# Routed expert tiles: each of the two transposes of the activated rows put alone between two products of the last gate/up chunk

### What is the reference?

```python
sorted_x = xf[tok]                                   # rows gathered by expert
g = jax.lax.ragged_dot(sorted_x, gate_w, group_sizes)    # C=512 -> H=256
u = jax.lax.ragged_dot(sorted_x, up_w, group_sizes)
h = jax.nn.silu(g) * u
o = jax.lax.ragged_dot(h, down_w, group_sizes)           # H=256 -> C=512
o = o * w.reshape(-1)[order][:, None]
routed = jnp.zeros_like(xf).at[tok].add(o)
```

### What was edited?

`turn_h` now issues one transpose at a call. The two calls are made inside `gate_up`, in the last of the four chunks: one transpose before its first product and one before its second. The wait on `dve_gu` moves with the first, the signal `pe_ht` with the second. After the gate/up products only the four transposes of x stand ahead of the down products. At the end of the kernel the two transposes of the last tile stand together, as before.

```diff
-                def gate_up(j, u, place):
+                def gate_up(j, u, place, early):
 
                     pe.wait_ge(dve_x, j + 1)
                     for k in range(KC):
                         for a, b in ((0, 0), (0, 1), (1, 0)):
+                            if k == KC - 1 and early and (a, b) != (1, 0):
+                                turn_h(j - 1, (u - 1) % UN, b)
                             last = nc.tensor.matmul(b_gu[u % 2][:], xp[a][:, u % 2, k, :],
                                                     wgu[b][:, bass.ds(place, 1), k, :].rearrange("p a n -> p (a n)"),
                                                     start=(k == 0 and a == b == 0), stop=(k == KC - 1 and a == 1))
                     last.then_inc(pe_gu, 1)
 
-                def turn_h(j, u):
-
-                    pe.wait_ge(dve_gu, j + 1)
-                    for k in range(KH):
-                        last = nc.tensor.transpose(b_h[u % 2][:, k * P:(k + 1) * P], hf[:, u % 2, k * P:(k + 1) * P], ident[:])
-                    last.then_inc(pe_ht, 1)
+                def turn_h(j, u, k):
+
+                    if k == 0:
+                        pe.wait_ge(dve_gu, j + 1)
+                    one = nc.tensor.transpose(b_h[u % 2][:, k * P:(k + 1) * P], hf[:, u % 2, k * P:(k + 1) * P], ident[:])
+                    if k == KH - 1:
+                        one.then_inc(pe_ht, 1)
...
-                    gate_up(j, u, place)
+                    gate_up(j, u, place, not isinstance(j, int) or j >= 1)
                     turn_x(j + 2, (u + 2) % UN, g + 1 if u >= UN - 2 else g)
-                    if not isinstance(j, int) or j >= 1:
-                        turn_h(j - 1, (u - 1) % UN)
                     if not isinstance(j, int) or j >= 2:
                         down(j - 2, (u - 2) % UN, turn.place(u - 2))
```

More of the change, by code:

```diff
@@ L1281, in _ @@
                 end = UN * last_turn + UN - 1
-                turn_h(end, UN - 1)
+                for k in range(KH):
+                    turn_h(end, UN - 1, k)
                 down(UN * last_turn + UN - 2, UN - 2, field(pe, UN * last_turn + UN - 2, 1, E) & (RING - 1))
```

### Where does the old version spend its time?

The page is one execution under the profiler, slowest core; times in us unless marked ns, Lnnn a source line. Parts: engine busy times, 40 slices in busy tenths (PEclk is TensorE's granted clock), DMA queues, the critical chain, the costliest instruction groups (busy, mean ns, idle before and its releaser), DMA issues.

```text
span 3922.7 us, 92670 instructions
## 1 busy us (share of the span) xinstructions
PE 3834.2 (98%) x19160; PEld 3179.8 (81%) x19161; DVE 1691.2 (43%) x4076; ACT 1507.8 (38%) x3339; POOL 1921.1 (49%) x1598
## 2 busy tenths in 40 slices
PE   6999999999999969999999999999999999999998
PEld 5888888888888858888888888888888888888886
DVE  4655555555555633333333333333333333333343
ACT  3222222222222224444444444444444444444444
POOL 1353343333343425555555555555555555555554
PEclk7999999999999989999999999999999999999999
DMA  5121121121122136666666676667676666777766
GB/s 183 44 66 44 44 59 51 49 60 44 50 61 44 33 88 113 113 139 120 113 144 115 114 144 113 143 115 145 113 144 113 144 144 113 145 144 145 146 144 128
DMA packets 296940, 409.20 MB, mean 104 GB/s; under 512 B 116137, under 2 KB 151345, under 8 KB 296817
## 3 DMA queue, kind: packets, MB, share of 16 engines
q0 software_dynamic: 135872, 280.60, 38.2%
q1 hardware_dynamic: 160946, 127.03, 12.3%
HBM read 228.29 MB, written 179.19 MB: 104 GB/s over the span
## 4 chain that ended last, share of the span: by engine, by line
PE 62%; issue 1%; DVE 0%; ACT 0%; ACTq 0%; DVEq 0%; SPq 0%; DMA 0%; POOL 0%; POOLq 0%
PE bank L1232 36%; PE bank L1250 18%; PE bank L1223 4%; PE bank L1241 3%; DVE w_dn_l L30 0%; ACTq L1068 0%; SPq L1068 0%; ACT w_dn_h L1320 0%; DVEq L1079 0%; DMA trow<-tile_table 0%; ACT w_gu_h L1320 0%; ACT x_h L1294 0%; DVE turns L1444 0%; DVE w_gu_l L30 0%; ACTq L1320 0%
## 5 line engine op out<-in xcount | busy, mean ns | idle before, releaser
L1185 POOL DMA_INDIRECT out_dram<-o_rows,to_row x532 | 862.0, 1620 | 930.6 <-issue 750.2
L425 POOL DMA_INDIRECT slot_list<-ent,pos x512 | 504.5, 985 | 822.3 <-PE bank L451 377.0
L1398 DVE TENSOR_TENSOR e_hf<-bank,e_sg 128x256 f32<-128x256 f32 x532 | 225.6, 424 | 1554.6 <-ACT e_sg L1300 1162.6
L1232 PE MATMUL bank<-w_gu_h,x_h 128*128 x2128 | 831.5, 391 | 10.1 <-DVE x_l L30 5.1
L1232 PE MATMUL bank<-w_gu_h,x_l 128*128 x2128 | 830.9, 390 | 0.0
L1232 PE MATMUL bank<-w_gu_l,x_h 128*128 x2128 | 828.9, 390 | 0.0
L1169 POOL DMA_INDIRECT x_rows<-y_rows,from_row x536 | 535.5, 999 | 213.3 <-issue 129.2
L1300 ACT ACTIVATE e_sg<-bank 128x256 f32<-128x256 f32 x532 | 204.4, 384 | 833.5 <-PE bank L1232 831.8
L1232 PEld LDWEIGHTS bank<-w_gu_h,x_h 128*128 128x128 f32 x2128 | 399.9, 188 | 102.1 <-issue 18.9
L1232 PEld LDWEIGHTS bank<-w_gu_h,x_l 128*128 128x128 f32 x2128 | 400.1, 188 | 83.5
L1232 PEld LDWEIGHTS bank<-w_gu_l,x_h 128*128 128x128 f32 x2128 | 400.0, 188 | 82.3
(11 more groups left out here) (244 smaller groups left out, 5988.9 us busy)
## 6 DMA issues: line engine op xcount, KB each, us to landing
xin<-in_x_dram SPq DMA_DIRECT2D x16, 1024.0 KB, 5.8
y_rows<-yrow SPq DMA_DIRECT2D x64, 256.0 KB, 3.1
stage_d<-in_x_dram SPq DMA_DIRECT2D x16, 1024.0 KB
out_dram<-stage_d SPq DMA_DIRECT2D x16, 1024.0 KB, 8.4
raw_gu<-in_L_ffn_gate_w_dram SPq DMA_DIRECT2D x29, 512.0 KB
raw_gu<-in_L_ffn_up_w_dram SPq DMA_DIRECT2D x29, 512.0 KB
raw_d<-in_L_ffn_down_w_dram SPq DMA_DIRECT2D x29, 512.0 KB
lists<-slot_list SPq DMA_DIRECT2D x538, 1.0 KB
```

Of the source, the lines that this page charges most:

```text
L425: nc.gpsimd.indirect_dma_start(slots, bass.IndirectOffsetOnAxis(ap=pos[v][:, t, k:k + 1], axis=0), ent[v][:, t, k, :], None).then_inc(scat ...
L1185: nc.gpsimd.indirect_dma_start(out, bass.IndirectOffsetOnAxis(ap=to_row[u][:].bitcast(U32), axis=0), og[u][:], None, compute_op=ALU.add).t ...
L1232: last = nc.tensor.matmul(b_gu[u % 2][:], xp[a][:, u % 2, k, :], wgu[b][:, bass.ds(place, 1), k, :].rearrange("p a n -> p (a n)"), start=( ...
L1398: nc.vector.tensor_tensor(hf[:, u % 2, :], b_gu[u % 2][:, H:2 * H], sg[:, u % 2, :], ALU.mult).then_inc(dve_gu, 1)
```

### How fast was the old version?

| what | value |
|---|---|
| median of three runs | 3939.05 us |
| profiled execution: its time | 3924.35 us |
| profiled execution: its span | 3922.7 us |
| mean granted TensorE clock | 0.988 |
| TensorE matmul busy | 3834.2 us, 98% of the span |
| TensorE weight loads busy (overlap matmuls) | 3179.8 us, 81% |
| VectorE, ScalarE, GpSimd busy | 43%, 38%, 49% |
| chain that ended last: gate/up products (L1232) | 36% of the span |
| the same: down products (L1250) | 18% |
| the same: x transposes (L1223), h transposes (L1241) | 4%, 3% |
| TensorE idle before gate/up products, whole kernel | 10.1 us |

### What happened to the run time?

Slower: a run takes 0.81% more time than it did.

The changed kernel took 3961.4 us (median of 6 runs, 3959.49 to 3965.13) against 3935.05 us before: a ratio of 1.0081, 95% interval 1.006 to 1.0101. It is slower by 0.8%, inside the 2% that counts as no change, but clear of noise. One of the six times of before, 15044.9 us, lies far off the other five (3921.2 to 3939.05 us) and is left out of the ratio; it is in the median.

What follows compares the result with a forecast made beforehand. TensorE's own issue time was taken to bound the routed stage. Transposes were to add +0.02 us a tile, 11 us for 532 tiles, and the earlier wait nothing: 3948 us, 8 times in 10 between 3915 and 3985.

Steps and rivals of the forecast that it cites:

- only its own issue time counts: Routed stage: TensorE's matmul part is busy for 98% of the span and idles only 10.1 us, ahead of gate/up products.
- the earlier wait is free: Wait for h, moved into gate/up: rows of h were ready at 2502.45 and first needed after about 2505, costing nothing.
- its own sum: Routed stage: +0.02 us a tile taken, from between 0 and +0.05; for 532 tiles 11 us.
- the price of a single transpose: Last transpose before a product costs 0.11 us, against 0.085 for one before another transpose.
- almost no fixed price: Transpose groups: six cost 0.54 us and four 0.37, 0.09 each in both, so a group has almost no fixed price.
- upper end: Transposes of one tile: 0.37 + 2 x 0.11 = 0.59 us in place of 0.54, +0.05; 27 us for 532 tiles.
- an exposed weight load of the product behind: Single transposes between gate/up products: each still leaves the weight load of the product behind it exposed.
- The rival: Each change between product and transpose stalls the pipeline: +0.16 us a tile, 85 us, 4024 us; over 2% slower, chance 0.07.

### Why was the prediction right in the outcome and too low in the size?

The main cause of the slower time: a transpose that stands alone between two products makes the product behind it start 108 to 119 ns later than it would, so the two of h cost 227 ns a step (a step is the work on one tile of 128 rows), where inside the group, behind the transposes of x, the same two had cost 60 + 112 = 172. Less 2 ns in the x group that is +53 ns, or 28 us over 528 steps. A second part, products of 512 columns that follow at up to 235 ns in place of 227, adds 30 ns a step, 16 us. A few us come back at the changes of expert weights. The kernels were measured at 3961.4 and 3935.05 us, ratio 1.0081 (1.006 to 1.0101).

Point by point:

- That TensorE bounds the stage and only its own issue time counts was right. Its idle time ahead of gate/up is 7.2 us after and 10.1 before, and the other engines' busy times are the same.
- That the earlier wait is free was right: h was ready 2.6 us before its first load.
- That little would change, 3948 us in a range of 3915 to 3985, held: 3961.4 us. The size was low: 9 us were forecast over the given 3939.05 (its own sum, +0.02 us for 532 tiles, makes 11), and 26 were measured between the medians (0.8%, some 32 us, by the ratio).
- The step that failed is the price of a single transpose. The prediction said that six in a group cost 0.09 us each, with "almost no fixed price", and that a single one costs 0.09 to 0.11. It took 0.37 + 2 x 0.11 = 0.59 us in place of 0.54 as the upper end and then used less than half, +0.02. Measured is 0.365 + 0.227 = 0.592 against 0.539, so that upper end was the value. The average of 0.09 hid unlike neighbours: 85 ns from x to x, 60 from x to h, 112 from h to h, 110 from a transpose to a product. With h moved as a pair into the last gate/up chunk, the kernel took 3955.23 us, 1.0075 of before, nearly as much as with two single ones (1.0081), and a step 4.713 us. With two of x moved in its place, and h left behind x, it took 3946.45 us, 1.0047 of before, and a step 4.692. Of the 53 ns a step, 44 come with taking h away from x (365 + 218 ns with the pair against 539) and 9 with splitting the pair. The 60 ns place directly behind x is most of what the change gave up.
- A term was missing: slower products. With all six transposes kept in one group and only moved into the last gate/up chunk, the group cost what it had (538 ns against 539), yet the products took 24 ns a step more, and the kernel 3933.19 us, 1.0019 of before (1.0005 to 1.0034). It shows that most of this part can come from where the transposes stand, without their being apart.
- Its reason, that what costs is an exposed weight load of the product behind (one that is not hidden under a running matmul), is refuted as far as the price should follow the size of the load. With that load cut from 128 to 64 columns its record shrank from 0.19 to 0.13 us, yet the two intervals behind the single transposes were 108 and 109 ns (133 and 108 with the whole load), the step 4.721 us against 4.722, and the kernel took 3959.64 us.
- The rival, that each way from transpose to product stalls for 0.17 us and the kernel takes 4024 us, was too dear: a single transpose costs 0.11 to 0.12 in all. With all six transposes alone the kernel took 4037.79 us, ratio 1.0284; of the added step 112 ns are the transposes and 92 the slower products.

The granted clock of the changed kernel in the routed stage (stretch: its length, busy us of PE, PEld, DVE, ACT and POOL, PEclk, DMA share, GB/s):

```profile
1430.00:2250.00 820.00, 819.67 (x4165) 666.64 (x4164) 273.30 (x704) 350.76 (x879) 449.91 (x347) 1.00 0.64 119
2250.00:3000.00 750.00, 749.66 (x3803) 608.91 (x3803) 265.35 (x660) 333.11 (x819) 417.12 (x318) 1.00 0.66 128
```

PEclk, the granted share of the full clock, is 1.00 in both, the full 2.4 GHz, as in the same stage of the kernel before (1.00 over 1425 to 2975 us). The slower products are not the clock's.

What stays open: why x to h takes 60 ns and h to h 112, and what makes products follow at 231 to 235 ns in place of 227. The first is seen in every profile here in which h stands behind x; neither was isolated. The surplus of the products over 18 x 226.7 ns grows with the number of places where transposes break into an open accumulation, but not in proportion: 19 ns a step with none (29 with x turned by ordinary products), 43 to 49 with one, 49 to 59 with two, 111 with six. Whether the break itself or something that comes with it costs this, no run separates. An fp32r transpose of h was not tried. Also open is why the first of the two single transposes takes 133 ns to its product and that product only 213 to the next.

By the Trainium skill, "TensorE: Matmul & The Clock Gate", section "Back-to-back issue gap", a stream of weight loads and matmuls of 128 columns goes at about 81 ns each. The 84 to 88 ns between transposes of x come near it. The 108 ns or more of ordinary 128-column products in their place and the 112 of one float32 transpose behind another do not agree.

### What carries over to other kernels?

A short matmul was not hidden here by putting it between two long ones. On a TensorE that hardly idled it cost time of its own wherever it stood, and alone between products it cost 108 to 119 ns against 60 to 112 in a group. Before moving one, read the intervals of weight-load starts by pair of neighbours, not the group's average: moving h away from x cost 0.75 to 0.81%, moving two of x instead cost 0.47%, and no arrangement tried was faster than one group.

### What did the runs show of the hardware that was not expected?

- The interval from a transpose to a product behind it is 108 to 110 ns, whether the transpose is fp32r or float32 and whether the product loads 128 or 64 columns of weights. The one exception is the first single transpose of the changed kernel: 133 ns, and 213 from its product to the next transpose.
- Ordinary fp32r products of 128 columns, used as transposes, follow at 108 to 137 ns where true transposes of the same data follow at 85.
- A float32 transpose directly behind an fp32r one follows at 60 ns, less than either kind behind itself (112 and 85).
- Products of 512 columns have an undisturbed pace of 227 ns, and of 230 to 235 for many near transposes, with the same granted clock (1.00). With a transpose in every chunk nearly all are slow: 111 ns a step in surplus over 18 products, against 19 in the kernel before.
